# Edge attention in 32x32 TensorE tiles: masked weights on ScalarE in place of placing DMAs

### What is the reference?

```python
Q = (x @ Wq.T + bq).reshape(-1, 8, 32)      # K, V likewise
scores = jnp.einsum('ehd,egd->ehg', Q[src], K[dst]) * scale
attn = softmax(scores, axis=-1)
msg = jnp.einsum('ehg,egd->ehd', attn, V[dst]).reshape(-1, 256) + edge_emb[edge_type]
messages = segment_sum(msg @ Wo.T + bo, src, 6250)
out = layernorm(x + messages)
```

### What does the change do?

Every edge's scores, softmax and weights now stay in the 32-partition group that the edge's row was gathered to. Queries are written compactly into `qd` (one ScalarE activation in place of four). A score is now four 32x32 matmuls on the diagonal of the array, accumulated over i; a value matmul is four 32-row tiles, one to each of four PSUM banks, issued with the row group changing fastest; VectorE transposes from the four banks. One exponential over all partitions stands for sixteen, and one weight multiplication for two; four ScalarE activations with a per-partition scale `own` write `ad`. The DMAs that placed the weights and the filling of the old `ad` are gone. The value matmuls follow one step behind the scores, not two, and `pq` has one buffer. In the second stage the order of `pos` and `kind_i` is adapted.

```diff
+QUAD = 32
+QROW = 2 * BPT * QUAD + H
...
-        qd = sb("qd", [P, 2, TPS * BPT, 4 * H])
+        qd = sb("qd", [P, 2, BT, QROW])
...
-                def spread_out(s, k):
-                    sp.wait_ge(weighed, s + 1)
...
-                    for n in range(BLK // 2):
-                        r = slice(2 * SLOTS * n, 2 * SLOTS * (n + 1))
-                        sp.dma_start(ad[r, k % 2, 2 * n:2 * n + 2, :],
-                                     at[r, :, :, :, :].rearrange("p b j g h -> p b (j g h)")).then_inc(spread[k % RING], 16)
...
-                    for q in range(4):
-                        r = slice(32 * q, 32 * q + 32)
-                        last = act.activation(qd[r, k % 2, :, H * q:H * q + H], qt[r, :, :], ACT.Copy)
-                    last.then_inc(q_spread, 1)
+                    act.activation(qd[:, k % 2, :, 0:QROW - H].rearrange("p i (x c) -> p i x c", c=QUAD)[:, :, :, 0:H],
+                                   qt[:, :, :].rearrange("p (i x) h -> p i x h", i=BT), ACT.Copy).then_inc(q_spread, 1)
...
-                    for x in range(4):
-                        for q in range(4):
-                            last = act.activation(
-                                ex[32 * q:32 * q + 32, k % 2, :, :, :].rearrange("p (f i) g h -> p i f g h", i=BT)[:, x],
-                                sx[32 * x:32 * x + 32, k % 2, :, H * q:H * q + H].rearrange("p (f g) h -> p f g h", f=2),
-                                ACT.Exp, scale=SCALE)
-                    last.then_inc(exped, 1)
+                    act.activation(ex[:, k % 2, :, :, :].rearrange("p f g c -> p (f g c)"),
+                                   sx[:, k % 2, :, :].rearrange("p g c -> p (g c)"), ACT.Exp, scale=SCALE).then_inc(exped, 1)
+                def mask(s, k):
+                    act.wait_ge(weighed, s + 1)
                     if late(s, 2):
+                        act.wait_ge(valued, 2 * s - 2)
+                    for b in range(BPT):
+                        last = act.activation(ad[:, k % 2, b, :], ex[:, k % 2, :, :, :].rearrange("p f g c -> p (f g c)"),
+                                              ACT.Copy, scale=own[:, b:b + 1])
+                    last.then_inc(masked, 1)
...
                         for b in range(BPT):
                             for i in range(BT):
-                                last = pe.matmul(ps[32 * i:32 * i + 32, k % 2, half, :, SLOTS * b:SLOTS * b + SLOTS],
-                                                 qd[:, k % 2, BPT * (BT * half + i) + b, :],
-                                                 kt[:, half, i, :, SLOTS * b:SLOTS * b + SLOTS],
-                                                 start=True, stop=True, tile_position=(0, 32 * i))
+                                of = (half * BPT + b) * QUAD
+                                for q in range(4):
+                                    r = slice(QUAD * q, QUAD * q + QUAD)
+                                    last = pe.matmul(ps[r, k % 2, half, :, SLOTS * b:SLOTS * b + SLOTS],
+                                                     qd_flat[r, k % 2, i * (QROW - H) + of:i * (QROW - H) + of + QUAD],
+                                                     kt[r, half, i, :, SLOTS * b:SLOTS * b + SLOTS],
+                                                     start=(i == 0), stop=(i == BT - 1), tile_position=(QUAD * q, QUAD * q))
...
                     for half in range(2):
                         for g in range(H):
                             for x in range(BT):
-                                j = BT * half + x
-                                last = pe.matmul(po[32 * x:32 * x + 32, k % 2, P * half:P * half + P],
-                                                 kv[:, k % RING, j, HD + g * DH:HD + (g + 1) * DH],
-                                                 ad[:, k % 2, :, (j * H + g) * H:(j * H + g + 1) * H],
-                                                 start=(g == 0), stop=(g == H - 1), tile_position=(0, 32 * x))
+                                for q in range(4):
+                                    r = slice(QUAD * q, QUAD * q + QUAD)
+                                    last = pe.matmul(po[QUAD * x:QUAD * x + QUAD, q, QUAD * half:QUAD * half + QUAD],
+                                                     kv[r, k % RING, BT * half + x, HD + g * DH:HD + (g + 1) * DH],
+                                                     weights[r, :, half, g, x, :],
+                                                     start=(g == 0), stop=(g == H - 1), tile_position=(QUAD * q, QUAD * x))
```

TensorE's step changes its order so:

```diff
                         scores(s, k)
-                    if has(s - 3):
-                        sum_blocks(s - 3, (k - 3) % UNROLL)
+                    if has(s - 1):
+                        values(s - 1, (k - 1) % UNROLL)
                     if has(s + 2):
                         a, c = before(i, k, -2)
                         take_q(a, c, s + 2)
                     if has(s - 2):
-                        a, c = before(i, k, 2)
-                        values(a, c, s - 2)
+                        sum_blocks(s - 2, (k - 2) % UNROLL)
```

More of the change, by code:

```diff
@@ L51 @@
 BPT = 4
-BLK = 4 * BPT
+QUAD = 32
 RING = 5
@@ L106, in build @@
         turned_row = sb("turned_row", [P, P])
-        bit_i = sb("bit_i", [P, 2], I32)
-        own = sb("own", [P, 2])
+        bit_i = sb("bit_i", [P, 1], I32)
+        own = sb("own", [P, BPT])
         blk_pos = sb("blk_pos", [P, 2, P])
@@ L650, in _ @@
                 for h in range(2):
-                    last = dve.tensor_scalar(pos_n[:, h, :], by_super[:, h, :], start_f[:, h:h + 1], None, ALU.subtract)
+                    for f in range(2):
+                        last = dve.tensor_scalar(pos_n[:, h, :].rearrange("p (q i f b) -> p f q i b", q=4, f=2, i=BT)[:, f],
+                                                 by_super[:, h, :].rearrange("p (q f i b) -> p f q i b", q=4, f=2, i=BT)[:, f],
+                                                 start_f[:, h:h + 1], None, ALU.subtract)
                 link(last)
@@ L654, in _ @@
                 for h in range(2):
-                    for half in range(2):
-                        last = dve.tensor_copy(pos[:, h, :].rearrange("p (i f q b) -> p f i q b", i=BT, f=2, q=4)[:, half],
-                                               pos_n[:, h, :].rearrange("p (q f i b) -> p f i q b", q=4, f=2, i=BT)[:, half])
+                    last = dve.tensor_copy(pos[:, h, :].rearrange("p (i q x) -> p i q x", i=BT, q=4),
+                                           pos_n[:, h, :].rearrange("p (q i x) -> p i q x", i=BT, q=4))
                 link(last)
@@ L661, in _ @@
                 for h in range(2):
[L662 to L666, removed]
+                    last = dve.tensor_scalar(
+                        kind_i[:, :].rearrange("p (h i x e) -> p h i x e", h=2, i=BT, x=8)[:, h],
+                        done_i.rearrange("p (h x i e) -> p h i x e", h=2, i=BT, x=8)[:, h],
+                        KIND_SHIFT, KINDS, ALU.logical_shift_right, ALU.bitwise_and)
                 link(last)
@@ L688, in build @@
             taker = sb("taker", [P, 2, P], FP32, c3)
-            valid = sb("valid", [P, UNROLL, 2, TPS], FP32, c3)
+            valid = sb("valid", [P, UNROLL, TPS], FP32, c3)
             qt = sb("qt", [P, TPS * BPT, H], FP32, c3)
@@ L693, in build @@
             mx = sb("mx", [P, 2, 4 * H], FP32, c3)
[L694 to L698, removed]
+            ex = sb("ex", [P, 2, 2, H, 4 * H], FP32, c3)
+            den = sb("den", [P, 2, 4 * H], FP32, c3)
+            rm = sb("rm", [P, 2, 4 * H], FP32, c3)
+            ad = sb("ad", [P, 2, BPT, 2 * H * 4 * H], FP32, c3)
             mt = sb("mt", [P, 2, HD + KINDS], FP32, c3)
@@ L710, in build @@
             kv_in = [sem(f"kv_in{r}") for r in range(2 * RING)]
-            spread = [sem(f"spread{r}") for r in range(RING)]
             q_turned, q_spread, k_turned, scored = sem("q_turned"), sem("q_spread"), sem("k_turned"), sem("scored")
             s_turned, shifted, exped, weighed, valued = sem("s_turned"), sem("shifted"), sem("exped"), sem("weighed"), sem("valued")
+            masked = sem("masked")
             m_turned, member_built, blocks_summed = sem("m_turned"), sem("member_built"), sem("blocks_summed")
-            summed_copied, sums_out, ad_clear = sem("summed_copied"), sem("sums_out"), sem("ad_clear")
-            zero_c_set = sem("zero_c_set")
+            summed_copied, sums_out, tails_clear = sem("summed_copied"), sem("sums_out"), sem("tails_clear")
             taker_built, q_made = sem("taker_built"), sem("q_made")
@@ L786, in body @@
                         load_q(s + 3, (k + 3) % UNROLL)
-                    if has(s - 3):
-                        store(s - 3, (k - 3) % UNROLL)
-                    if has(s - 1):
-                        spread_out(s - 1, (k - 1) % UNROLL)
+                    if has(s - 2):
+                        store(s - 2, (k - 2) % UNROLL)
                     if k % HALF_RING == HALF_RING - 1 and has(s):
```

(117 more changed lines are left out.)

50 lines of the change are left out of this document (14 added, 36 removed).

### What does the profiler show before the change?

One profiled execution on the slowest core, in us unless ns is written; L12 is line 12 of the kernel. 1 busy time (PEld: TensorE's weight loads), 2 busy tenths in 40 slices (PEclk: granted clock), 3 DMA queues, 4 the chain that ended last, 5 costly groups with the idle time before them and its releaser, 6 DMA issues. The chain is left out here.

```text
span 3718.8 us, 131752 instructions
## 1 busy us (share of the span) xinstructions
PE 2355.0 (63%) x49505; PEld 1975.4 (53%) x49505; DVE 2732.7 (73%) x4322; ACT 1790.7 (48%) x5250; POOL 2111.0 (57%) x2028
## 2 busy tenths in 40 slices
PE   8947301366666666666666666666666676667768
PEld 7923201355555555555555555555555565556646
DVE  8899998577777676777677776767677776678823
ACT  0012300455555565556555655556555555566612
POOL 0013200577666776676666766677667766677723
PEclk9999755687788887788788887778888878788865
DMA  1063100588888888888788888788888888864432
GB/s 36 0 213 114 67 0 0 170 247 239 224 227 231 237 234 224 229 230 238 224 230 231 242 228 229 219 241 235 226 230 231 237 230 224 224 137 84 83 90 80
DMA packets 397471, 679.84 MB, mean 183 GB/s; under 512 B 127779, under 2 KB 253522, under 8 KB 396780
## 3 DMA queue, kind: packets, MB, share of 16 engines
q0 software_dynamic: 158048, 423.44, 41.3%
q1 hardware_dynamic: 225500, 234.22, 22.8%
q10 hardware_dynamic: 13360, 14.07, 1.1%
HBM read 566.02 MB, written 71.54 MB: 171 GB/s over the span
## 5 line engine op out<-in xcount | busy, mean ns | idle before, releaser
L822 POOL DMA_INDIRECT kv<-kv_tab,slot_idx x1912 | 1983.9, 1038 | 1116.6 <-issue 565.5
L915 PE MATMUL po<-ad,kv 128*32 128x128 f32 x30592 | 1212.8, 333 | 702.1 <-DMA ad<-at 696.8
L915 PEld LDWEIGHTS po<-ad,kv 128*32 128x32 f32 x30592 | 1150.6, 137 | 801.3 <-issue 800.0
L858 ACT ACTIVATE ex<-sx 32x128 f32<-32x128 f32 x3824 | 1175.5, 307 | 451.0 <-DVE sx L1044 405.3
L843 ACT ACTIVATE qd<-qt 32x256 f32<-32x256 f32 x956 | 395.8, 414 | 565.4 <-DVE qt L978 390.9
L985 DVE STREAM_TRANSPOSE kt<-kv 128x1024 f32<-128x1024 f32 x478 | 564.9, 1220 | 0.0
L899 PE MATMUL ps<-kt,qd 128*32 128x64 f32 x15296 | 388.1, 230 | 228.9 <-issue 143.7
L899 PEld LDWEIGHTS ps<-kt,qd 128*32 128x32 f32 x15296 | 314.7, 115 | 295.3 <-issue 283.5
L1053 DVE TENSOR_TENSOR at<-ex,rm 128x512 f32<-128x512 f32 x478 | 309.0, 687 | 172.3 <-DMA ad<-at 171.4
L996 DVE STREAM_TRANSPOSE mt<-po 128x256 f32<-128x256 f32 x239 | 105.5, 442 | 427.1 <-PE po L915 401.7
L1029 DVE STREAM_TRANSPOSE sx<-ps 128x512 f32<-128x512 f32 x239 | 168.1, 703 | 163.8 <-PE ps L899 157.9
(11 more groups left out here) (182 smaller groups left out, 1741.7 us busy)
## 6 DMA issues: line engine op xcount, KB each, us to landing
ad<-at SPq DMA_DIRECT2D x1912, 64.0 KB
sums<-summed SPq DMA_DIRECT2D x239, 136.0 KB
kv<-kv_tab,slot_idx POOLq DMA_INDIRECT x1912
q_win<-q_rows SPq DMA_DIRECT2D x239, 128.0 KB
pos_row<-head_pos SPq DMA_DIRECT2D x239, 64.0 KB
kv_tab<-qkv SPq DMA_DIRECT2D x49, 256.0 KB, 2.0
sums<-zero ACTq DMA_DIRECT2D x1, 6936.0 KB, 21.8
q_rows<-zero ACTq DMA_DIRECT2D x1, 6528.0 KB, 38.5
```

The source lines that it names most:

```text
L822: gp.indirect_dma_start(out=kv[:, r, j, :], out_offset=None, in_=kv_tab, in_offset=bass.IndirectOffsetOnAxis(ap=slot_idx[:, k, j:j + 1].bi ...
L858: last = act.activation(ex[32 * q:32 * q + 32, k % 2, :, :, :].rearrange("p (f i) g h -> p i f g h", i=BT)[:, x], sx[32 * x:32 * x + 32, k ...
L915: last = pe.matmul(po[32 * x:32 * x + 32, k % 2, P * half:P * half + P], kv[:, k % RING, j, HD + g * DH:HD + (g + 1) * DH], ad[:, k % 2, : ...
```

### How long did it take before?

| | before |
|---|---|
| time, median of 3 runs | 3700.83 us (3698.09 to 3705.25) |
| profiled execution, its own time | 3720.57 us |
| its span | 3718.8 us |
| PE (matmul) busy | 2355.0 us, 63% |
| PEld (weight load) busy | 1975.4 us, 53% |
| DVE busy | 2732.7 us, 73% |
| ACT busy | 1790.7 us, 48% |
| POOL busy | 2111.0 us, 57% |
| DMA: gathers (q0) | 423.44 MB, 41.3% of 16 engines |
| DMA: the SyncE queue (q1), placing included | 234.22 MB, 22.8% |
| DMA: instruction fetch (q8) | 427 packets, 7.00 MB, 0.8% |

### Faster or slower?

New time over old: 1.812, so slower.

The kernel after takes 6700.14 us (median of 4 runs, 6691.45 to 6705.63) against 3699.46 us (median of 4 runs, 3686.02 to 3705.25): a ratio of 1.812, with a 95% interval of 1.807 to 1.817. It is 3000 us slower.

A forecast was written before the change was run, and what follows sets the result against it. The prediction took the weights-masks-values-scores loop (9.9 to 11.3 us) over a 10.67 us gather floor, with an allowance, as 11.3 us a step: 0.75 us less than 12.05, times 239, saves 180 us, giving 3520 us (3340 to 4160).

The forecast's parts named there:

- 8 to 11.3 us a step: TensorE in the edge stage: time needed for 256 score records, 512 value records and 1.1 us for the two others.
- a record costs at most 13 ns: TensorE matmuls: 64 score records in 1.08 us, 13 ns apart, taken as an upper bound on an instruction's cost.
- its slower end at 4160 us: Whole kernel: top of the range, reached if instruction supply holds the edge step; slower was given 0.40.
- instruction supply holding a step at 14 us: TensorE's instruction stream in the edge stage: 1544 instructions a step might arrive too slowly, making the time 4160 us.
- the chain of weights, placing DMAs and value matmuls: Edge stage before the change: said to end last, TensorE waiting about 2.9 us a step for these DMAs.
- a floor of 10.67 us a step: GpSimd's gathers in the edge stage: their busy time plus issue gaps were said to set this minimum.
- The four masks: ScalarE masking activations added between weights and values: estimated at about 2.4 us.
- the loop of weights, masks, values and scores: Edge-stage dependency loop over two steps: 8.4 us VectorE work, 3.9 us other, plus matmuls, giving 9.9 to 11.3 us.

### Why was the prediction wrong?

The forecast was 3520 us (3340 to 4160), the measured time 6700 us. The main cause: the change quadruples TensorE's score and value instructions, which takes a step of the edge stage from 392 matmul and weight-load instructions to 1544. This core gets them 256 at a time (one 16 KB packet, by queue q8), at best every 3.47 us and on average every 3.90 us. The 6.3 packets of a step make it 24.6 us where it was 12.05 us. In the trace every pause of TensorE's matmuls of over 1 us ended 1.06 to 1.85 us after such a packet had landed. The old kernel with its score and value matmuls merely cut in four by columns, everything else of it kept, took 6887.57 us against 3709.36 us: the larger number of instructions does the whole damage without any other part of the change.

- The prediction gave TensorE 8 to 11.3 us a step, since a record costs at most 13 ns. This is the step that failed. The 13 ns from one start to the next were read from 64 score records in 1.08 us, which with their loads are 128 instructions, half a packet. A rate inside a burst bounds what the engine needs once the instructions are there; it says nothing of how fast they come. In the kernel after, 128 value records run in as little as 1.27 us, under 10 ns each and better than assumed, and then TensorE stands still for some 2.2 us. Sustained, a record costs 27 ns at the least (3.47 us over 128) and 32 ns on average (24.6 us over 772).

- The kernel before hid this bound. It needed 1.8 packets a step of 12.05 us, 6.7 us apart, and its 128 value records took 3.70 us by their own columns, longer than the 3.47 us at which packets can come.

- The prediction put its slower end at 4160 us, with instruction supply holding a step at 14 us. The slower side was named with the right mechanism and the wrong price. The page before had what was needed: 7.00 MB in 427 instruction packets are 16.4 KB each, and the records and weight loads of a step can be counted. A price for a packet could be had from the old kernel's timeline of TensorE, at the return of its loop:

```profile
2137.46 0.43 PE L899 MATMUL ps<-kt,qd 128*32 128x64 f32 x4 [4.80 <-ACT qd L843]
2141.66 1.92 PE L899 MATMUL ps<-kt,qd 128*32 128x64 f32 x60 [3.77 <-issue]
```

Four score records ran, and the other 60 of the same run of matmuls came 3.77 us later, with no wait in the program between them; one packet started at 2139.00 and landed at 2140.24, 1.42 us before they did. Six packets at that price are about 23 us a step; 11 us more than 12.05 us, times 239, put the time at 6300 us. That is an estimate made after the result, from one pause.

- The prediction held that the chain of weights, placing DMAs and value matmuls ended last, and that without it GpSimd's gathers set a floor of 10.67 us a step. The floor is borne out. With a quarter of the score and value matmuls, spread over four tiles (392 instructions a step, the other scores and messages left out), and all else of the change, the kernel took 3391.08 us against 3718.45 us, and its step of 10.6 us was the gathers' (1949.6 us busy and 568.1 us of issue gaps over 239 steps are 10.5 us). The four masks took 2.54 us a step, as estimated (2.4 us), and did not set the step there. That the placing DMAs alone were the wait worth removing is not shown by a run of its own.

- Two sums of the prediction are slightly off, and nothing hangs on them. By its own terms the loop of weights, masks, values and scores starts at 9.6 us a step, not 9.9 (12.3 us and 6.8 us, over two steps), and 14 us a step make 4166 us.

- It was neither the small tiles nor the columns nor the clock. The old kernel, cut up but with its tiles of 128 rows, was as slow. With a quarter of the columns and the same instructions the time was 6795.72 us, and with the same columns in 512 instructions fewer a step it was 5123.02 us, 6.5 us a step less. Bursts started 3.47 us apart at a granted clock of 0.50 and of 0.88. Nor was it contention: with two of eight gathers it stayed at 6613.04 us.

Open: what TensorE would need for the full work of the new layout if instructions came freely can't be seen from these runs, since fewer instructions also meant less or wider work. It is open too why the next packet starts only when a burst is nearly over, and why some bursts follow after 3.75 or 4.02 us and others after 3.47 us.

### What carries over to other kernels?

Before splitting matmuls, count TensorE's instructions a step (two records and two weight loads for each fp32 matmul here), divide by 256, and multiply by the time from packet to packet that the trace shows (3.47 us at best and 3.90 us on average here); if that exceeds the step, the split loses whatever it saves elsewhere. Gaps on "issue" behind bursts of one fixed count (here 128 records with their loads), at no fixed place in the program, are the mark of it, and the starts and ends of the instruction packets in the trace confirm it. An idea that removes a wait is best paid for with few wide matmuls. Where there must be many, each record should stream some 27 ns to cover its own fetching; that is an estimate from 3.47 us over 128 records.

### What did the runs show of the hardware?

- Instructions of TensorE: 64 bytes each, 256 to a packet; bursts at best 3.47 us apart, with the DMA engines at 2% (at 65% 4.02 us, once), for tiles of 32 or 128 rows and for 8, 32 or 64 columns.
- A packet takes 0.97 us (median), but the next one never started in the first 1.0 us of a burst, and a burst started 1.06 to 1.85 us after its packet had landed, in the kernel after. So the fetch was bound by this sequence and not by bandwidth: 16 KB in 3.47 us are 4.7 GB/s.
- The return of a loop of ten steps left TensorE idle for 5.27 to 7.24 us in the kernel after (21 returns).
- 32x32 tiles with the row group changing fastest do run fast inside a burst: 128 value records in 1.27 us. 64 score records on one tile alone took 6.92 us at half clock; on four diagonal tiles they took 1.93 us.
- The granted clock fell to 0.64 on average, between the two levels of 1.2 and 2.4 GHz, when TensorE ran in short bursts with gaps (before it was 0.81); with even shorter matmuls (a quarter of the columns) it stayed at 0.50, 1.2 GHz. Neither bounded the kernel after: burst starts were 3.47 us apart at either level.
